# One Strassen level in the feed-forward, probability-stationary attention and bf16 weight copies in an eight-core sandwich block

## The diff under test

One Strassen (Winograd) level replaces the plain products of f1, f2 and f3: both operands are cut in quarters, and seven quarter products stand for eight. The seven sums of the weights' quarters have values from a handful of small integers; the kernel makes them once, with integer operations on VectorE, as one-byte float8 codes in 96 units (`made_units`: load a unit, compute it, store it to DRAM). 22 units are made in qkv of block 0, 10 in qkv of block 1, and 26, 26 and 12 in f1, f2 and f3 of block 0, where blocks 0 to 3 all read the codes back as pieces of 256 KB with no cast and no pass over the slot. The activations' sums are made on VectorE, and it and ScalarE combine the seven products out of three rotating PSUM banks. In the attention the probabilities become the stationary operand and the values, with a column of ones, the moving one (129 columns), and each head's result is scaled and transposed back. Projection weights are copied once to bf16 in DRAM (in block 0's and block 1's feed-forward) and read from there in wo of block 2, qkv of block 3 and wo of block 3. The big activation buffers become one map (`big`) in which the stages lie, the ring ten slots of 2 KB per partition; the first four rows of x have buffers of their own.

```diff
+    w8_h = [nc.dram_tensor(f"w8_{n}", [112, 128, 2048], U8, kind="Internal").ap()
+            for n in range(3)]
+    wqb_h = nc.dram_tensor("wqb", [34, 128, D], BF16, kind="Internal").ap()
+    wob_h = nc.dram_tensor("wob", [32, 128, D], BF16, kind="Internal").ap()
...
+    big = sbt("big", [128, 144 * KIB], BF16)
...
+    def stage_buf(u):
+        if u < U_EARLY:
+            return big[:, STG:STG + 8 * 1024].bitcast(U32)
+        return xf[:, :].bitcast(U32)
+
+    def raw(u):
+        return stage_buf(u)[:, (u % 2) * 1024:(u % 2) * 1024 + 1024]
+
+    def made(u):
+        return stage_buf(u)[:, 2048:2048 + 1792]
...
+    def gen_load(e, u):
+        e.dma_start(out=raw(u).bitcast(U8), in_=k_h[u // 32][u % 32]
+                    ).then_inc(sGR[u >= U_EARLY][u % 2], 16)
...
+        e.wait_ge(sGD, u + 1)
+        e.dma_start(out=dst[:, :, lo:lo + 1024].rearrange("k p f -> p k f"),
+                    in_=made(u).bitcast(U8).rearrange("p (k f) -> p k f", k=7)
+                    ).then_inc(sGO[u >= U_EARLY], 16)
+
+    def units_stored(e, count):
+
+        if count > 0:
+            e.wait_ge(sGO[0], 16 * min(count, U_EARLY))
+        if count > U_EARLY:
...
+                gen_load(gp, U_EARLY)
+                gen_load(gp, U_EARLY + 1)
+                done = 0
+                for u in range(U_EARLY, N_UNITS):
+                    gen_store(gp, u)
+                    if u + 2 < N_UNITS:
+                        gen_load(gp, u + 2)
+                    if u % 3 == 0 and done < COPIES_0:
+                        copy(done)
+                        done += 1
...
+                for c in range(COPIES_0, 66):
+                    gw.wait_ge(sPc, BASE["f1", 1] + 7 * (c - COPIES_0) + 1)
+                    copy(c)
+                gp.wait_ge(sCpO, 16 * 32)
+                ring_load(("wo", 2), False)
+                gp.wait_ge(sCpQ, 16 * 34)
...
+                        if i == 0:
+                            last = 2 * (m // 7) + 2 if layer < 2 else 8 * (m // 28) + 8
+                            units_stored(sw, 32 * layer + last)
+                        sy.dma_start(out=pieceu(n), in_=w8_h[layer][m]
+                                     ).then_inc(sW[0][n % NS], 16)
...
-                    t.matmul(pb[DN0 + hh % 2][:, qs:512], on1[:, :],
-                             PT[:, g % 4, 0:wd], start=(kt == 0), stop=last)
-                    t.matmul(pb[PV0 + hh % 2][:, qs:512], Vb[:, kt, :],
-                             PT[:, g % 4, 0:wd], start=(kt == 0), stop=last
-                             ).then_inc(sPV, 1)
...
+                        m = t.matmul(pb[b][:, (qt % 2) * 256:(qt % 2) * 256 + 129],
+                                     PT[:, g % 4, qt * 128 - qs:qt * 128 - qs + 128],
+                                     Vb[:, kt, 0:129],
+                                     start=(kt == 0 and qt % 2 == 0),
+                                     stop=(kt == 4 * i + qt),
+                                     skip_group_check=True)
+                    m.then_inc(sPV, 1)
...
+                    for qt in range(4):
+                        m = t.transpose(pt[AT0][:, qt, :], AN[:, hh % 2, qt, :], idt[:])
+                    m.then_inc(sAT, 1)
...
+                        for k in range(7):
+                            n = BASE[stage] + 7 * p + k
+                            bk = (a, b, g, a, b, g, a)[k]
+                            if k < 3:
+                                bank(bk)
+                            elif k == 3:
+                                tw.wait_ge(sM2, q + 1)
+                            else:
+                                tw.wait_ge(sVd, 6 * q + (1, 2, 3)[k - 4])
+                            landed(n)
+                            for c in range(16):
+                                if p == 0:
+                                    ready(stage, k, c, q0)
+                                m = t.matmul(half2(bk),
+                                             piece8(n)[:, c * 128:(c + 1) * 128],
+                                             op_moving(src, SLOT_OF[k], c),
+                                             start=(c == 0 and k in (0, 1, 2, 6)),
+                                             stop=(c == 15),
+                                             skip_group_check=True)
+                                if c == 15:
+                                    m.then_inc(sPc, 1)
+                                if c % 4 == 3:
...
+                def made_units(lo, hi):
+
+                    for u in range(lo, hi):
+                        r, o = raw(u), made(u)
+                        late = u >= U_EARLY
+                        vw.wait_ge(sGR[late][u % 2],
+                                   16 * ((u - U_EARLY * late) // 2 + 1))
+                        v.tensor_scalar(r[:, :], r[:, :], 6, None,
+                                        ALU.logical_shift_left)
+                        v.drain()
+                        units_stored(vw, u)
+                        yield
+                        w = [r[:, 256 * n:256 * n + 256] for n in range(4)]
+                        d = [o[:, 256 * n:256 * n + 256] for n in range(7)]
+                        v.tensor_tensor(d[0], w[2], w[0], ALU.bitwise_xor)
+                        v.tensor_tensor(d[1], w[1], w[3], ALU.bitwise_xor)
+                        yield
+                        v.tensor_tensor(d[2], w[1], w[0], ALU.bitwise_xor)
+                        v.tensor_tensor(d[5], w[3], w[0], ALU.bitwise_xor)
+                        yield
+                        v.tensor_tensor(d[6], w[2], w[1], ALU.bitwise_xor)
+                        v.tensor_scalar(o[:, 768:1280], r[:, 0:512], 1, 0xB8B8B8B8,
+                                        ALU.logical_shift_left, ALU.bitwise_xor)
+                        v.drain()
+                        yield
+                        for k, b in ((0, 0), (1, 1), (2, 0), (5, 0), (6, 1)):
+                            v.scalar_tensor_tensor(d[k], w[b], 1, d[k],
+                                                   ALU.logical_shift_left,
+                                                   ALU.bitwise_or)
+                            if k in (1, 5):
+                                yield
+                        v.drain()
+                        v.tensor_scalar(o[:, 0:768], o[:, 0:768], 0xC0C0C0C0, None,
+                                        ALU.bitwise_xor).then_inc(sGD, 1)
+                        yield
 
                 def row_stats(use):
...
+                def sums(i, hp):
+
+                    base = h_base(i)
+                    s = [op_half(base, n, hp) for n in range(7)]
+                    v.tensor_tensor(s[4], s[0], s[2], ALU.add)
+                    v.tensor_tensor(s[6], s[1], s[2], ALU.add)
+                    v.tensor_tensor(s[5], s[0], s[3], ALU.add)
+                    v.tensor_tensor(s[1], s[1], s[0], ALU.subtract)
+                    v.tensor_tensor(s[3], s[3], s[2], ALU.subtract).then_inc(sSum, 1)
...
+                def hidden(stage, dst, p, k):
...
+                    if k == 1:
+                        vw.wait_ge(sM2, q + 1)
+                        v.tensor_tensor(e, half(b), e, ALU.add).then_inc(sVd, 1)
+                    if k == 2:
+                        vw.wait_ge(sVd, 6 * q + 1)
+                        v.tensor_tensor(e2, half(g), e, ALU.subtract).then_inc(sVd, 1)
+                    if k == 3:
+                        v.tensor_tensor(f, half(a), e, ALU.subtract)
+                        v.tensor_scalar(o[1], half2(a), n2[0], 0.0, ALU.mult, n2[1]
+                                        ).then_inc(sVd, 1)
+                    if k == 4:
+                        vw.wait_ge(sVd, 6 * q + 3)
+                        v.tensor_tensor(e2, half(b), e2, ALU.add)
+                        v.tensor_scalar(o[3], half2(b), s2, 0.0, ALU.mult, ALU.max
+                                        ).then_inc(sVd, 1)
+                        if p == 9:
+                            v.tensor_scalar(o[1], o[1], cs[:, 0:1], None, ALU.mult)
+                    if k == 5:
+                        v.tensor_tensor(tt, half(g), f, ALU.add).then_inc(sVd, 1)
+                        v.drain()
+                        v.tensor_scalar(
+                            o[0], tt.rearrange("p (h n) -> p h n", h=2),
+                            s2, 0.0, ALU.mult, ALU.max).then_inc(sOp, 1)
...
+                        v.tensor_tensor(o[4], o[0], o[2], ALU.add)
+                        v.tensor_tensor(o[6], o[1], o[2], ALU.add)
+                        v.tensor_tensor(o[5], o[0], o[3], ALU.add)
+                        v.tensor_tensor(o[1], o[1], o[0], ALU.subtract)
+                        v.tensor_tensor(o[3], o[3], o[2], ALU.subtract).then_inc(sOp, 1)
...
-                            v.reciprocal(DR[:, :], pb[DN0 + hh % 2][:, :]
-                                         ).then_inc(sATe, 1)
...
+                        v.reciprocal(rec[:, 2 * z:2 * z + 2], pb[PV0 + z][:, 128::256])
+                        v.drain()
```

(209 more changed lines are left out.)

729 lines of the change are left out of this document (490 added, 239 removed).

## The computation

```python
D, NUM_HEADS, HEAD_DIM = 4096, 32, 128           # x: (8, 2048, 4096) f32
def _L0_attn_ref(hidden_states, Wqkv, Wo):
    qkv = hidden_states @ Wqkv                   # 32 query heads, one key head, one value head
    scores = jnp.einsum('bqhd,bkd->bhqk', q, k) * scale
    scores = jnp.where(causal[None, None], scores + alibi[None], NEG_INF)
    probs = jax.nn.softmax(scores, axis=-1)
    attn = jnp.einsum('bhqk,bkd->bqhd', probs, v).reshape(B, S, H)
    return attn @ Wo
def conn_dense(kernel, x):                       # kernel: (4096, 4096) bool
    return x @ jnp.where(kernel, 1.0, -1.0)
def _L0_ffn_ref(x, k0, s0, k1, s1, k2, s2):
    h = jax.nn.relu(s0 * conn_dense(k0, x)) * 2.0
    h = jax.nn.relu(ei_dense(h, k1, s1, P)) * 2.0    # last 819 inputs times -4
    return ei_dense(h, k2, s2, P)
x = x + _layernorm(_L0_attn_ref(_layernorm(x), Wqkv, Wo))
x = x + _layernorm(_L0_ffn_ref(_layernorm(x), k0, s0, k1, s1, k2, s2))
```

## Where the time went without the edit

| | |
|---|---|
| time, median of 3 runs | 6108.97 us (5701.9 to 6385.39) |
| profiled execution, span of the slowest core | 5730.1 us (cores 5666.2 to 5730.1) |
| TensorE matmul busy | 5370.7 us (94%) of 25,986 matmuls |
| VectorE busy | 1898.9 us (33%) |
| ScalarE busy | 1369.7 us (24%) |
| DMA, cast queue | 679.52 MB, 48.1% of 16 engines |
| DMA, plain queue | 168.21 MB, 8.3% of 16 engines |
| TensorE granted clock, mean of that core | 0.971 |

### Profiler output for the unedited kernel

The page is one execution under the profiler, slowest core; times in us unless marked ns, Lnnn a source line. Parts: engine busy times, 40 slices in busy tenths (PEclk is TensorE's granted clock), DMA queues, the critical chain, the costliest instruction groups (busy, mean ns, idle before and its releaser), DMA issues.

```text
span 5730.1 us, 67498 instructions; the slowest of 8 cores (5666.2 to 5730.1 us)
## 1 busy us (share of the span) xinstructions
PE 5370.7 (94%) x25986; PEld 2484.9 (43%) x25986; DVE 1898.9 (33%) x2138; ACT 1369.7 (24%) x3321; POOL 355.6 (6%) x652
## 2 busy tenths in 40 slices
PE   4999989999997899999999879999999999999995
PEld 2444444444443444444444334444444444444442
DVE  2552213544321321444432232133333115342223
ACT  1321114322100112743310011185444101000000
POOL 0000000000000000000000000000000000000000
PEclk9999999999998999999999989999999999999886
DMA  5669995333359898222234989922222766564333
GB/s 137 124 113 193 179 205 141 118 118 117 140 151 217 172 204 184 103 104 103 103 126 153 208 180 204 194 84 94 89 89 92 141 158 229 189 236 154 132 125 147
DMA packets 117388, 852.04 MB, mean 149 GB/s; under 512 B 13395, under 2 KB 13524, under 8 KB 13652
## 3 DMA queue, kind: packets, MB, share of 16 engines
q0 software_dynamic: 93312, 679.52, 48.1%
q1 hardware_dynamic: 23764, 168.21, 8.3%
HBM read 856.07 MB, written 67.11 MB: 161 GB/s over the span
## 4 chain that ended last, share of the span: by engine, by line
PE 84%; DMA 12%; DVE 2%; ACT 1%; issue 1%; DVEq 1%; SPq 0%; ACTq 0%; POOLq 0%
PE pb L473 43%; PE pb L507 28%; DMA wst<-wq 5%; PE pb L408 4%; PE pb L428 4%; PE pb L410 4%; DMA xf<-x1sp 3%; DMA out<-xf 2%; DMA xf<-x 1%; DVE xf L623 1%; PE pb L463 0%; DVE bnx L564 0%; PE pb L441 0%; ACT Xb L772 0%; DVE xf L628 0%
## 5 line engine op out<-in xcount | busy, mean ns | idle before, releaser
L795 ACT ACTIVATE PT<-pb,eb_sb 128x64 bf16<-128x64 f32 (+4 forms) x2720 | 1004.9, 485 | 1223.4 <-PE pb L428 614.0
L473 PE MATMUL pb<-Xb,wst 128*128 128x512 bf16 x4224 | 952.2, 383 | 40.8 <-DMA wst<-wq 31.2
L473 PE MATMUL pb<-Ub,wst 128*128 128x512 bf16 x4096 | 987.3, 382 | 0.0
L507 PE MATMUL pb<-wst,Qb 128*128 128x512 bf16 x4096 | 905.3, 384 | 43.4 <-DMA wst<-wo 38.4
L507 PE MATMUL pb<-wst,Vx 128*128 128x512 bf16 x4096 | 934.5, 394 | 5.7 <-DVE wst L557 5.7
L473 PE MATMUL pb<-Vx,wst 128*128 128x512 bf16 x3072 | 758.0, 379 | 0.0
L557 DVE TENSOR_SCALAR wst<-wst 128x4096 bf16<-128x4096 bf16 x384 | 480.8, 1254 | 816.6 <-DMA wst<-k 816.6
L473 PEld LDWEIGHTS pb<-Xb,wst 128*128 128x128 bf16 x4224 | 412.3, 99 | 536.6 <-issue 74.7
L507 PEld LDWEIGHTS pb<-wst,Vx 128*128 128x128 bf16 x4096 | 412.0, 101 | 525.5 <-issue 163.2
L507 PEld LDWEIGHTS pb<-wst,Qb 128*128 128x128 bf16 x4096 | 402.8, 99 | 539.8 <-issue 73.6
L473 PEld LDWEIGHTS pb<-Ub,wst 128*128 128x128 bf16 x4096 | 401.2, 98 | 465.1 <-issue 33.8
(11 more groups left out here) (54 smaller groups left out, 1919.7 us busy)
## 6 DMA issues: line engine op xcount, KB each, us to landing
wst<-k POOLq DMA_DIRECT2D x384, 1024.0 KB, 5.0
wst<-wq POOLq DMA_DIRECT2D x136, 1024.0 KB, 19.1
wst<-wo POOLq DMA_DIRECT2D x128, 1024.0 KB, 11.7
xf<-x SPq DMA_DIRECT2D x64, 1024.0 KB, 14.7
x1sp<-xf SPq DMA_DIRECT2D x32, 1024.0 KB, 15.9
xf<-x1sp SPq DMA_DIRECT2D x32, 1024.0 KB, 12.5
out<-xf SPq DMA_DIRECT2D x32, 1024.0 KB, 5.1
eb_sb<-ebias SPq DMA_DIRECT2D x1, 288.0 KB
```

The lines of the kernel that those rows point to most:

```text
L473: m = t.matmul(pb[b][:, :], w[:, c * 128:(c + 1) * 128], fm(src, c), start=(c == 0), stop=(c == 31))
L507: m = t.matmul(pb[b][:, :], src[:, c * TB + tl * 128: c * TB + tl * 128 + 128], w[:, ii * 512:(ii + 1) * 512], start=(c == 0), stop=(c == 31))
L795: m = s.activation(PT[:, g % 4, off:off + w], pb[S0 + g % 2][:, off:off + w], AF.Exp, bias=eb[:, col:col + 1], scale=SCALE)
```

## A guess before measuring

The prediction took TensorE to bound the kernel (busy 1061.9 of 1080 us over block 0's feed-forward). Its sum was 5730 - 585 + 300 = 5445 us; it forecast 5430 us, range 5130 to 5850.

## On the chip

The kernel now needs 4.3% more time.

The changed kernel is slower: 1.0432 times the time before, 95% interval 1.0404 to 1.0461. Its six runs gave a median of 6163.3 us (5935.0 to 6419.7), six of the kernel before 6043.6 us (5685.7 to 6385.4).

The account below looks back on a forecast made before the run.

Parts of the forecast that it names:

- 300 us were put back for making the weight sums: Block 0's and block 1's unit-making stages: time added to the forecast for making the weight sums, 300 us.
- the two qkv stages, for which the prediction had 30: qkv of blocks 0 and 1: making units there adds some 30 us.
- What the change saves: Whole kernel: Strassen products, new attention and shorter start together take about 585 us off 5730.
- the earlier start: Start of the kernel, TensorE busy 57 of 143 us: buffers for the first four rows shorten it by 40 us.
- Strassen alone: Feed-forward matmuls, 2903 us busy: seven products for eight take an eighth of the columns, saving 330 to 360 us.
- narrow matmuls keep the rate: Feed-forward: 256-column matmuls should keep the rate, since 128-column ones took 58 ns against 224 ns for 512.
- The attention was to save 0.16 us a step: Attention: dropping denominator matmuls saves 244 us, 512 transposes add 30 us; 205 us net.
- 800 us against 490 that TensorE needs: f1 and f2 of block 0: 52 units and waits for stores make some 800 us where TensorE needs about 490.
- 5 us of VectorE's work for a unit: f1 and f2 of block 0: each of 52 units takes about 5 us of VectorE, by estimate.
- 5 to 8 us of waiting for a store: f1 and f2 of block 0: with one output buffer, VectorE stops at each unit another 5 to 8 us.
- For f3 it had 40 us: f3 of block 0: making its units adds 40 us.
- The strongest way to a slower kernel: 64 late units at 20 us each, 1280 us against TensorE's 680, plus blocks 1 and 2 attention stalls: about 5850 us; slower 0.12.

## Looking back

### Why the prediction was wrong

The prediction was 5430 us, faster; the kernel took 5936 us, slower by 4.3%. The mechanism that costs the time was named in it. The step that failed is its size: 300 us were put back for making the weight sums, and making them costs 710 us. In the main (440 us) that is VectorE standing in program order behind the units' transfers, with TensorE behind it; and 237 us of the price fall in the two qkv stages, for which the prediction had 30.

**What the change saves: 585 us predicted, 460 measured.** With the making of the weight sums left out altogether, the kernel takes 5226.1 us, 0.919 of the kernel before. Of the 460 us, read on core 0, the feed-forward stages with the attention in them give 413, the earlier start 31 (96.2 to 65.5 us; 40 were predicted), the projections 17.

- Strassen alone is seen in f1 and f2 of the last block, where nothing else runs: 444.5 us became 397.2, that is 10.6%, and not the 12.5% of the columns. With 28 us in each f3 (223.3 to 195.5 us, block 0 without the units) that is some 300 us over all twelve products, by this estimate, where 330 to 360 were predicted. 1792 matmuls of 256 columns take 196.8 us, 110 ns each, where 1024 of 512 columns took 221.0 us, 216 ns each. The prediction's claim that narrow matmuls keep the rate held to within 2%.
- The attention was to save 0.16 us a step (205 us over 1280). With the 47 us of Strassen taken off, f1 and f2 of block 1 save 54 us over 384 steps and those of block 2 save 65 over 512: 0.13 to 0.14 us a step. Right in kind, somewhat too large.
- The bf16 copies of the projection weights, for which the prediction counted nothing, seem to bring little: wo of block 2, qkv and wo of block 3, which read them, are 62 us shorter, but f3 of block 1, beside which copies run, takes 239 us (TensorE waits 29.9 us there for its code pieces), 44 more than the 195 us of f3 of block 0 without the units. No run took the copies out alone.
- Not in the prediction at all: the early projections became longer. Without any units, wo of blocks 0 and 1 take 268 and 315 us (238 and 302 before), and TensorE waits 22 and 52 us there for weight pieces, where it waited 0 and 16. Whether the buffers for weight pieces, 2.5 MB now and 4 MB before, do this was not tested.

**What the making of the sums costs: 300 us predicted, 710 measured.** This is the main cause of the outcome: 5936.3 us with it, 5226.1 us without. A chain of kernels splits it, in the order in which parts were taken away; another order could share it out otherwise:

- 440 us are VectorE's standing behind the units' transfers (5936.3 to 5496.0 us, where the stores still run, out of a table that nobody writes, so that VectorE need not wait for them, and loads are issued one unit earlier). It works in order, and behind its wait stand the attention's masks and the combining of products that TensorE needs. Moving that one wait four slots later, the unit's operations and bytes unchanged, gave back 206 us.
- 184 us are the stores' traffic (5496.0 to 5311.7 us). Without the waits for stores, the DMA engines are 97% busy in f1 and f2 of block 0, and TensorE waits 44 us in f1 and f2 and 51 us in f3 of block 0 for its own weight pieces. VectorE has not quite stopped standing there: in qkv of block 0 it still waits 58 us for the units' loads, which come late.
- 86 us are the integer work together with the units' loads (5311.7 to 5226.1 us). The integer work is the part that looked largest in the diff.

The terms of the prediction one by one. For f1 and f2 of block 0 it had 800 us against 490 that TensorE needs; the measured figures are 897 and 494, so the estimate was short by a quarter: 310 us expected, 404 found. Its parts were good: 5 us of VectorE's work for a unit, for which it showed no row, measured 5.6 us (358 us for the 64 units made in the feed-forward), and 5 to 8 us of waiting for a store measured 6.5 us from issue to landing. For f3 it had 40 us; 67 were found. For the two qkv stages it had 30 us, and there it was far off: qkv of block 0 went from 288 us without units to 479 with them, qkv of block 1 from 275 to 321, 237 us together. In qkv of block 0 every one of 128 attention steps needs a mask from VectorE, and VectorE stood behind the stores of 22 units for 182 us; the prediction had costed the same wait in f1 and f2 and passed over it here, where TensorE, busy 281 of 289 us without the units, has no slack for it. And its own terms, 310 + 40 + 30 = 380 us, were entered as 300. The error of 506 us (5936 for 5430) is thus made up of 410 us too little put back and 125 us too much taken off, less 44 us by which its base of 5730 us lay above the 5686 us measured; the last 15 us are the step from its sum, 5445 us, down to the 5430 us it forecast.

**The half clock was not in the sum.** Here a pause in front of TensorE cost more than its length. In f1 of block 0 TensorE was busy 299 us, at a mean granted clock of 0.82, where 246 us at 1.00 suffice without the units: of the 202 us lost, 149 are idle time and 53 are the longer matmuls.

**The strongest way to a slower kernel** was named with the right mechanism: a chain of load, make and store that costs 20 us for each of the 64 units made in the feed-forward. Measured were 1160 us for 64 units, 18 us each. Its time, 5850 us, was too low because it, too, left out the qkv stages (237 us); the stalls that it added for blocks 1 and 2 did not come, as those blocks make no units. The chance of 0.12 for a slower kernel was low by the prediction's own figures: its 800 us for the 52 units of f1 and f2 were already 15 us each.

Only four blocks share the sums, which keeps the change from paying: blocks 1, 2 and 3 save 85, 149 and 65 us in their feed-forward stages, attention included, and the making takes 710, more than the 460 us that the rest of the change saves. What a second output buffer, or fewer stored bytes, would give back was not tried.

### What to carry to other kernels

A wait in an in-order engine's program holds up everything that stands behind it there, for other stages too: price each wait by what follows it in the program, and put it as late as the buffer allows. One-time preparation has to be charged in full to the few uses that follow, with its transfers as well as its arithmetic: here the arithmetic, with the loads, was 86 us of 710. When the pauses bring TensorE to the lower clock, add the longer matmuls: here 53 us beside 149 us of idle time in one stage.

### What the runs showed of the hardware

- Pauses of 4.7 and 6.4 us in front of TensorE were followed by matmuls at half the rate (11 in 2.56 us and 12 in 2.51 us, where 12 took 1.47 us between them); 827 us of the run passed at the lower clock, 236 us before.
- Matmuls with a float8 stationary and a bf16 moving operand of 256 columns ran at 110 ns each, so that two of them took about as long as one of 512 bf16 columns (216 ns).
- With 896 KB stores in runs of 1 KB beside them, 256 KB loads from another queue took 17.1 us to land instead of 4.5, at a DMA share of 0.97 and 252 GB/s. The Trainium skill ("DMA: Bandwidth & Descriptors", "Issuing engines are not separate DMA queues") says that transfers started by different engines run on the same 16 DMA engines; this agrees with it.
